# A four-part transformer block on 8 cores: when the bf16 weight copies are issued, how f is loaded, and how far the value products of the local attention run behind their scores

### Which function is being tuned?

```python
def _attn_a(X):                      # q, k, v and output 1024 wide, one head
    Q, K, V = X @ Wq.T + bq, X @ Wk.T + bk, X @ Wv.T + bv
    return softmax(causal(Q @ K.T / 32)) @ V

def _attn_b(x):                      # 16 heads of 64
    scores = causal(q @ k.T / 8)
    masked = keep_only_the_32_largest_of_each_row(scores)
    return softmax(masked) @ v  @ Wo.T + bo

def _layer(x):                       # _ffn is two of these, each with its own weights
    h = shift_token(x)
    q, k, v = split(h @ wqkv)                        # 1024 -> 3 * 512, 8 heads of 64
    q, k = rotary_xpos(l2norm(q) * qs, l2norm(k) * ksc)
    o = local_attention(q, k, v)     # 512 queries see their own and the previous 512 keys,
                                     # and no key more than 512 back
    x = x + o @ wo
    h = layernorm(shift_token(x)) * lg + lb
    a, g = split(h @ w1 + b1)                        # 1024 -> 2 * 2730
    return x + (a * gelu(g)) @ w2 + b2

x = L0_attn_a_X                                      # (8, 2048, 1024) f32
x = x + _attn_a(_layernorm(x))
x = x + _ffn(_layernorm(x))
x = x + _attn_b(_layernorm(x))
x = x + _ffn(_layernorm(x))                          # the same weights as the first _ffn
```

### What does the change do?

There are three parts. The copies of layer 0's weights are issued only when all four blocks of x have been loaded in `ln_project` (`xld` at 64), and those of layer 1's weights one by one between the w1 loads of the first `ffn`, nine in each of its first steps (`convert_piece` with k from 0 to 31). The load of `f_f` is cut in four DMAs of two 128-row chunks each, and each is issued when the MLP before has written the two outputs that free them. `pe_av` of key tile k - 2, and not k - 1, follows `pe_sims` of key tile k; the last two follow at the end of the group.

```diff
--- before.py
+++ after.py
@@ -493,7 +493,9 @@
             g.dma_start(w[i][:], dr[kind + "W" + x + "T"].rearrange(
                 "(c p) e -> p c e", p=128)).then_inc(wld[i].h, 16)
         if kind == "a":
-            convert_weights(K)
+            g.wait_ge(xld.h, xld.at(64))
+            for k in range(32):
+                convert_piece(K, 0, k)
 
     def sp_load(b):
         s = nc.sync
@@ -1041,19 +1043,23 @@
     st.close()
 
 
-def convert_weights(K):
+def convert_piece(K, li, k):
 
     g, dr = K.nc.gpsimd, K.dr
-    for li in range(2):
-        for nm in ("wqkv", "wo"):
-            done = K.sem["cv_%s%d" % (nm, li)]
-            g.dma_start(dr["c_" + nm][li], dr["f_" + nm][li]).then_inc(done.h, 16)
-        for c in range(NH1):
-            done = K.sem["cv_w1%s%d" % ("a" if c < 11 else "b", li)]
-            g.dma_start(dr["c_w1"][li, c], dr["f_w1"][li, c]).then_inc(done.h, 16)
-        for e in range(NCH):
-            done = K.sem["cv_w2%d" % li]
-            g.dma_start(dr["c_w2"][li, e], dr["f_w2"][li, e]).then_inc(done.h, 16)
+    if k == 0:
+        done = K.sem["cv_wqkv%d" % li]
+        g.dma_start(dr["c_wqkv"][li], dr["f_wqkv"][li]).then_inc(done.h, 16)
+    elif k == 1:
+        done = K.sem["cv_wo%d" % li]
+        g.dma_start(dr["c_wo"][li], dr["f_wo"][li]).then_inc(done.h, 16)
+    elif k < 2 + NH1:
+        c = k - 2
+        done = K.sem["cv_w1%s%d" % ("a" if c < 11 else "b", li)]
+        g.dma_start(dr["c_w1"][li, c], dr["f_w1"][li, c]).then_inc(done.h, 16)
+    else:
+        e = k - 2 - NH1
+        done = K.sem["cv_w2%d" % li]
+        g.dma_start(dr["c_w2"][li, e], dr["f_w2"][li, e]).then_inc(done.h, 16)
 
 
 def rotary_tables(K):
@@ -1126,7 +1132,7 @@
             at += 1
 
 
-def ffn(K, x_src, x_dst):
+def ffn(K, x_src, x_dst, convert):
 
 
 
@@ -1291,9 +1297,10 @@
         for hp in range(4):
             for k in range(n):
                 pe_sims(i, hp, k)
-                if k:
-                    pe_av(i, hp, k - 1)
+                if k >= 2:
+                    pe_av(i, hp, k - 2)
                 yield
+            pe_av(i, hp, n - 2)
             pe_av(i, hp, n - 1)
             yield
         t.wait_ge(son.h, son.at(4 * (i + 1)))
@@ -1372,7 +1379,7 @@
         s = nc.scalar
         b = block[i]
         if layer[i] == 0:
-            s.wait_ge(fld[i % 2].h, fld[i % 2].at(16 * (i // 2 + 1)))
+            s.wait_ge(fld[i % 2].h, fld[i % 2].at(64 * (i // 2 + 1)))
             if i:
                 s.wait_ge(qmm.h, qmm.at(12 * i))
             for q in range(4):
@@ -1546,7 +1553,7 @@
                             ALU.mult).then_inc(f0.h, 1)
             v.wait_ge(f0.h, f0.at(2 * i + 2))
             yield
-        v.wait_ge(fld[i % 2].h, fld[i % 2].at(16 * (i // 2 + 1)))
+        v.wait_ge(fld[i % 2].h, fld[i % 2].at(64 * (i // 2 + 1)))
         if i:
             v.wait_ge(halo.h, halo.at(4 * i))
         dve_halo(i, cin)
@@ -1629,18 +1636,18 @@
 
 
 
-    def sp_fload(i):
+    def sp_fload(i, q):
         s = nc.sync
         b = block[i]
         cols = slice(b * BL, (b + 1) * BL)
         if i >= 2:
-            s.wait_ge(bo1.h, bo1.at(8 * (i - 1)))
-        if layer[i] == 1:
+            s.wait_ge(bo1.h, bo1.at(8 * (i - 2) + 2 * q + 2))
+        if layer[i] == 1 and q == 0:
             for k in range(2):
                 s.wait_ge(sst[k].h, sst[k].at(64 * (i - 3)))
         src = x_src if layer[i] == 0 else dr["f_C"]
-        s.dma_start(f[i % 2][:, :, 1:BL + 1],
-                    src[:, cols].rearrange("(c p) t -> p c t", p=128)
+        s.dma_start(f[i % 2][:, 2 * q:2 * q + 2, 1:BL + 1],
+                    src[256 * q:256 * (q + 1), cols].rearrange("(c p) t -> p c t", p=128)
                     ).then_inc(fld[i % 2].h, 16)
 
     def sp_wload(g):
@@ -1711,8 +1718,8 @@
                 s.wait_ge(bo1.h, bo1.at(k + 1))
             dst = dr["f_C"] if li == 0 else x_dst
             s.dma_start(dst[rows, cols], ro[e % 2][:]).then_inc(sst[k % 2].h, 16)
-            if e == NCH - 1 and i + 2 < NS:
-                sp_fload(i + 2)
+            if e % 2 and i + 2 < NS:
+                sp_fload(i + 2, e // 2)
             yield
 
 
@@ -1746,6 +1753,9 @@
         for i in range(NS):
             for c in range(4, NH1):
                 pool_w1(i, c)
+                k = 9 * i + c // 2 - 2
+                if convert and c % 2 == 0 and k < 32:
+                    convert_piece(K, 1, k)
             if i + 1 < NS:
                 for c in range(4):
                     pool_w1(i + 1, c)
@@ -1765,7 +1775,8 @@
 
     def sp():
         s = nc.sync
-        sp_fload(0)
+        for q in range(4):
+            sp_fload(0, q)
         for li in range(2):
             for dst, src in ((lng, "f_lng"), (lnb, "f_lnb"), (b2, "f_b2")):
                 s.dma_start(dst[:, li, :], dr[src][li].rearrange("(a p) -> p a", p=128),
@@ -1773,7 +1784,8 @@
             s.dma_start(b1[:, li, :], dr["f_b1"][li]).then_inc(bld.h, 16)
         sp_wload(0)
         sp_wload(1)
-        sp_fload(1)
+        for q in range(4):
+            sp_fload(1, q)
         both(sp_attn, sp_mlp)
         for k in range(2):
             s.wait_ge(sst[k].h, sst[k].at(16 * 4 * NS))
@@ -1795,7 +1807,7 @@
                  (bo1, 8 * NS), (bo2, 32)):
         x.n += k
     for k in range(2):
-        fld[k].n += 64
+        fld[k].n += 256
         wql[k].n += 192
         rtr[k].n += 64 * NS
         w2l[k].n += 64 * NS
@@ -1866,9 +1878,9 @@
         build_tables(K)
         rotary_tables(K)
     attention_a(K, dr["x_fm"], x_A)
-    ffn(K, x_A, x_B)
+    ffn(K, x_A, x_B, True)
     attention_b(K, x_B, x_A)
-    ffn(K, x_A, x_out)
+    ffn(K, x_A, x_out, False)
     es.close()
     return nc
```

### Where does the old version spend its time?

How to read it: one execution, slowest core, us unless ns; L and a number is a source line. 1 busy time by engine, 2 the same in 40 slices (tenths; PEclk the granted TensorE clock), 3 DMA queues, 4 the chain that set the end, 5 groups by cost and what they waited for, 6 DMA issues and landing times. The chain is left out here.

```text
span 7227.1 us, 65414 instructions; the slowest of 8 cores (7132.2 to 7227.1 us)
## 1 busy us (share of the span) xinstructions
PE 4032.5 (56%) x19216; PEld 1655.7 (23%) x19216; DVE 3646.4 (50%) x4621; ACT 2370.8 (33%) x3328; POOL 1684.2 (23%) x1129
## 2 busy tenths in 40 slices
PE   1237468778888897412212111121036887888888
PEld 0113223333333333100000000000012333333333
DVE  2002242333322322699999999999923322332323
ACT  1112144443434423233233222232224444343441
POOL 2000000000000000256656666666510000000000
PEclk7668779888999998655555555555567998899989
DMA  7982423334443345212222222222132333443334
GB/s 125 116 107 59 124 72 117 88 116 124 135 131 107 117 141 140 64 38 55 50 49 53 55 42 49 48 54 49 36 119 64 107 101 102 134 139 119 109 114 147
DMA packets 593690, 672.02 MB, mean 93 GB/s; under 512 B 428032, under 2 KB 442368, under 8 KB 584960
## 3 DMA queue, kind: packets, MB, share of 16 engines
q0 software_dynamic: 79472, 334.66, 19.1%
q1 hardware_dynamic: 513872, 333.17, 17.7%
HBM read 565.87 MB, written 110.10 MB: 94 GB/s over the span
## 5 line engine op out<-in xcount | busy, mean ns | idle before, releaser
L1333 PE MATMUL f_pb<-f_h,f_w 128*128 128x512 bf16 x5632 | 1377.5, 403 | 105.5 <-ACT f_h L1449 40.1
L764 PE MATMUL b_ps<-b_K,b_Q 64*128 64x512 bf16 (+3 forms) x640 | 139.1, 503 | 1566.2 <-ACT b_S L840 1358.3
L916 DVE MAX8 b_top<-b_R 128x8 f32<-128x384 f32 (+15 forms) x768 | 955.4, 1290 | 0.3
L943 POOL TENSOR_SCALAR b_keep<-b_S,b_top 128x384 bf16<-128x384 f32 (+15 forms) x256 | 772.4, 3017 | 638.3 <-DVE b_top L916 577.9
L1610 DVE SCALAR_TENSOR_TENSOR f_ag<-f_pb,f_b,f_gt 128x512 bf16<-128x512 f32 x352 | 261.1, 750 | 1272.6 <-PE f_pb L1333 1272.5
L1729 POOL DMA_DIRECT2D f_w<-c_w x352 | 186.1, 529 | 2603.4 <-PE f_pb L1333 2525.5
L1333 PEld LDWEIGHTS f_pb<-f_h,f_w 128*128 128x128 bf16 x5632 | 562.0, 103 | 880.5 <-issue 359.9
L1345 PE MATMUL f_pb<-f_ag,f_w 128*128 128x512 bf16 x2816 | 676.0, 395 | 24.9 <-DMA f_w<-c_w 20.8
L909 DVE MATCH_REPLACE8 b_R<-b_top,b_R 128x128 f32<-128x128 f32 (+15 forms) x512 | 651.8, 1286 | 0.0
L946 POOL TENSOR_TENSOR b_P<-b_P,b_keep 128x384 bf16<-128x384 bf16 (+15 forms) x256 | 574.2, 2243 | 38.9 <-POOL b_keep L943 1.3
L1283 PE MATMUL f_pa<-f_wq,f_hs 128*128 128x512 bf16 x1536 | 393.4, 414 | 226.6 <-ACT f_hs L1389 155.7
(11 more groups left out here) (175 smaller groups left out, 5128.3 us busy)
## 6 DMA issues: line engine op xcount, KB each, us to landing
f_w<-c_w POOLq DMA_DIRECT2D x352, 512.0 KB, 4.0
f_w<-c_w POOLq DMA_DIRECT2D x128, 704.0 KB, 5.3
f_wq<-c_wqkv SPq DMA_DIRECT2D x48, 1024.0 KB, 6.5
c_w<-f_w POOLq DMA_DIRECT2D x44, 512.0 KB, 236.0
f_f<-x_A SPq DMA_DIRECT2D x8, 2048.0 KB, 15.1
f_C<-f_ro SPq DMA_DIRECT2D x64, 256.0 KB, 5.2
f_f<-f_C SPq DMA_DIRECT2D x8, 2048.0 KB, 16.1
f_xr<-x_A SPq DMA_DIRECT2D x64, 256.0 KB, 4.8
```

Of the source, the lines that this page charges most:

```text
L916: v.max(out=L[p][h][:, 8 * r:8 * r + 8], in_=R[p][h][:, 0:W]).then_inc(ssel.h, 1)
L943: q.tensor_scalar(keep[:, 0:W], S[g % 3][h][:, 0:W], L[p][h][:, 31:32], None, ALU.is_ge).then_inc(skp.h, 1)
L1333: done = t.matmul(psB[c % 2][:], w1[k % 4][:, sh, dc, :], h2[:, dc, :], start=(dc == 0), stop=(dc == NCH - 1))
```

### How long did it take before?

| what | value |
|---|---|
| time, median of 3 runs | 7200.85 us (7199.21 to 7281.65) |
| profiled execution, its own time | 7228.6 us |
| span of the slowest core in the profile | 7227.1 us (all cores 7132.2 to 7227.1) |
| mean granted TensorE clock, by core | 0.766 to 0.775 |
| busy PE / PEld / DVE / ACT / POOL | 56% / 23% / 50% / 33% / 23% |
| `ln_project` of `attention_a` | to 598.9 us, where the first dense scores start |
| dense attention | 598.9 us to about 839 us, where GpSimd issues the first w1 load of the first `ffn` |
| copies `c_w<-f_w` (w1 and w2, both layers) | 60 DMAs, issued from 65.0 to 94.3 us |
| `a_xt<-x_fm` and `x_A<-a_rt` in dense attention | 32 DMAs of 256 KB each, 3.9 and 3.2 us to landing |
| w1 loads `f_w<-c_w` | 352 of 512 KB, 4.0 us to landing |

### Did it help?

The edit saved 5.4% of the run time.

| | before | changed |
|---|---|---|
| median of 4 runs each | 7241.25 us (7199.21 to 7333.88) | 6841.9 us (6791.07 to 6973.64) |
| ratio of comparable runs | | 0.9459, 95% interval 0.9386 to 0.9532 |
| profiled execution, its own time | 7228.6 us | 6799.8 us |
| span of the slowest core in the profile | 7227.1 us | 6798.2 us |

What follows compares the result with a forecast made beforehand. The prediction took TensorE's waits, for x behind the weight copies and for the exponential, as the time to win: 7200 - 300 + 60 + 30 - 110 - 10 = 6870 us, with 6760 to 7010 us for 8 times in 10.

Steps and rivals of the forecast that it cites:

- the two largest terms: First projection's wait for x, about 300 us less; both ffns' value products waiting for the exponential, 110 us less.
- the value products: Both ffns: about 185 us of waits for the exponential; two tiles behind saves 110 us, some wait moving to scores.
- the wait for x: First projection: TensorE idles 311 us for blocks of x; with copies held back, about 300 us less.
- what the later copies do: Dense attention: layer 0's copies run until about 400 us, past its start near 290 us; 60 us lost.
- the contention itself: Dense attention: its 16 MB of x and output gets the small share x got for 110 us; 60 us lost.
- the copies in the first ffn: First ffn: layer 1's copies between w1 loads; the 3 MB piece and wider landing times cost 30 us.
- the f loads: Before the ffn projections: f in parts touches little of the 62.9 us wait, run through ScalarE and VectorE; 10 us saved.

### Why was the prediction right, and in which steps it was not?

The forecast was 6870 us, and 6841.9 us was measured, inside the stated range. The direction came from the two largest terms, but one of them was half of what was measured, and one cost stood in a place that the forecast did not name. That the sum still came out close is partly luck, as the last paragraph of this part shows.

**The main cause.** Two things made the kernel 5.4% faster, and within the noise they are equal in size. With the weight copies out of the way of x, the first projection lost 306 us of waiting (311 us before, 5 after) and got 115 us of a new wait at its end. With the value products two key tiles behind, the two ffns lost both the waits for the exponential (121 us in all) and some of the time at low clock (about 45 us of matmul time in each ffn, at a granted clock of 0.93 and not 0.90). Undoing the first alone gave 0.972 of the time before, undoing the second alone 0.978, and the whole change 0.946.

**Right: the wait for x.** The forecast took 300 of the 311 us away, since without copies a block of x lands sooner than TensorE is done with the one before. A block of x lands in 13.8 us now, against 95.0 us before, and 5.04 us of waiting are left.

**Wrong in mechanism: what the later copies do.** The forecast said that layer 0's copies would run on into dense attention and slow it by 60 us. Dense attention took 240.0 us on core 3 before and after. The copies held up the barrier instead: GpSimd's last copy was issued at about 222 us and landed 180.1 us later, at 402 us, the barrier opened at 404 us, and TensorE, done at 289 us, stood for 115 us. That it was the copies is shown by the kernel that issues them behind the barrier: the barrier then opened at 290 us. The forecast let dense attention start near 290 us with the copies still in flight and had no term for the barrier; in this kernel GpSimd did not get through it while its own DMAs were in flight. In the kernel before this cost nothing: its projection ended at about 598 us, and the DMA engines were no longer full from about 500 us on.

**Wrong in size: the contention itself.** In the kernel with the copies behind the barrier, dense attention took 422 to 438 us on cores 4 to 7, where it took 214 to 240 us in the changed kernel. Its first value products waited 190.59 us for the DMA transposes of the probabilities, as long as the copies ran. Between 310 and 470 us the copies moved 17.24 MB in 1024 packets, and the other queue 0.21 MB in 896. So with all 195 us of copies in this stage some 200 us were lost, about one for each that the copies ran. In the changed kernel they ran for another 113 us after the projection was done, so without the wait at the barrier an estimate is 110 us lost there, and not 60; no run shows that case. The forecast counted only x and the output as traffic of dense attention, with the share that x got beside the copies. It left out the transposes, whose packets of about 0.23 KB moved far fewer bytes. The Trainium skill, DMA: Bandwidth & Descriptors, section Queues, rings and completion order, tells of each DMA engine taking turns between queues by packets; the two counts fit that.

**Slightly too low: the copies in the first ffn.** The forecast gave them 30 us. With all copies early again the first ffn took 1753 us, with layer 1's copies in it 1796: 43 us in the median of the cores. A large part is a single wait for a w1 tile, of 10 to 25 us on the eight cores and 24.37 us on core 3. The DMA view of the changed kernel from 800 to 850 us shows it:

```profile
c_wqkv<-f_wqkv POOLq DMA_DIRECT2D x1, 3072.0 KB, 32.2
f_w<-c_w POOLq DMA_DIRECT2D x4, 512.0 KB, 30.2
```

The 3 MB copy is issued between two w1 loads of the same queue. The w1 loads around it land after 30.2 us, where the median of all w1 loads is 4.4 us, and the ring of four tiles runs dry.

**Forecast at half its size: the value products.** The forecast was 110 us for both ffns, from 185 us of waits. The waits themselves came out nearly as forecast. What the value products waited for, before and then after, in us and times:

```profile
  ACT f_P L1420: 184.8, 168
```

```profile
  ACT f_P L1427: 26.8, 26
```

With 37.2 us that moved to the scores, 121 us went. The room for it was reckoned a little wrong: the four matmuls of a group of value products take about 0.55 us in the rows below (6551.64 to 6552.19) and not 0.9 us, but with the products two tiles behind a group of scores comes in between as well. What the forecast left out is the clock. The timeline of TensorE before, in the second ffn, shows the matmuls behind some of the waits:

```profile
6539.38 0.30 PE L1248 MATMUL f_po<-f_P,f_V 128*64 128x256 bf16 x2 [1.87 <-ACT f_P L1420]
...
6540.33 3.63 PE L1333 MATMUL f_pb<-f_h,f_w 128*128 128x512 bf16 x16
...
6551.64 0.41 PE L1248 MATMUL f_po<-f_P,f_V 128*64 128x512 bf16 x2 [1.88 <-ACT f_P L1420]
...
6552.19 5.31 PE L1333 MATMUL f_pb<-f_h,f_w 128*128 128x512 bf16 x16
...
6559.10 0.35 PE L1248 MATMUL f_po<-f_P,f_V 128*64 128x384 bf16 x2 [0.23 <-ACT f_P L1420]
...
6559.55 3.63 PE L1333 MATMUL f_pb<-f_h,f_w 128*128 128x512 bf16 x16
...
6566.20 0.42 PE L1248 MATMUL f_po<-f_P,f_V 128*64 128x256 bf16 x2 [1.87 <-ACT f_P L1420]
...
6566.77 4.95 PE L1333 MATMUL f_pb<-f_h,f_w 128*128 128x512 bf16 x16
```

The same 16 matmuls take 3.63 us behind a wait of 0.23 us, and 5.31 and 4.95 us behind waits of 1.88 and 1.87 us. The granted clock is 0.69 from 6552 to 6557.5 us and 0.73 from 6566.7 to 6571.8 us, and 1.00 from 6559 to 6563.2 us: part of the longer ones ran at 1.2 and not at 2.4 GHz. Not every such wait is followed by this: the first one shown, of 1.87 us, is not, and the clock stayed at 1.00 from 6530 to 6548 us. With the products moved back alone, the second ffn of core 1 took 1849 and not 1743 us, with 44 us more of busy TensorE for the same matmuls and a granted clock of 0.91 and not 0.93. So 62 us of waits came with 44 us of slower matmuls. By the Trainium skill, TensorE: Matmul & The Clock Gate, Part 1, the throttled clock is the default and activity releases it; the rows agree in that the clock was lower where TensorE had waited more. Over the whole kernel the products' own move is worth about 0.032 of the time, 232 us give or take some 65, where 110 us had been forecast.

**Left open: the f loads.** The forecast gave them 10 us, since TensorE's wait ahead of the projections runs through ScalarE and VectorE. In the first ffn that wait is 74.5 us with f in four parts and with f whole. With f whole again and the rest as changed, the kernel took 0.9501 of the time before against 0.9459, within the intervals, so the loads are worth little, and whether it is 10 us is not shown.

**How the sum came out.** For the two ffns, the kernel with the copies early again shows what the products and the f loads save together: 1874 to 1753 us and 1865 to 1760 us, 226 us. Of these, 121 us are waits for the exponential. The slower matmuls are about 90 us: in the first ffn, on core 7, TensorE was busy for 1501.7 us before and 1457.3 us in that kernel, and in the second, on core 1, for 1504.0 us before and 1457.9 us after the change. The remaining 15 us are not assigned. With the wait for x (-306), the barrier (+115) and the spread copies (+43) this makes -374 us, against -330 us forecast and -390 us by the ratio (0.0541 of about 7200 us). The value products and f loads gave 106 us more than forecast, most of it by the clock. That outweighed the barrier, which cost 55 us more than the contention that it replaced in the sum, and the 13 us more for the spread copies. That these errors of opposite sign partly cancelled is luck.

### What carries over to other kernels?

Bulk DMAs that nothing needs soon should be kept away from the loads on the critical path, but also look at which barrier comes next behind their issue: here it opened only when they had landed. Beside DMA transposes they cost more than their bytes suggest, and a 3 MB piece in the queue of a small ring of buffers emptied the ring here; that cutting such a piece helps is likely, but no run tried it. Waits of TensorE in the middle of a matmul stream should be priced with the slower matmuls behind them, here 106 us in all for 62 us of waits.

### What did the runs show of the hardware?

- GpSimd did not come through an engine barrier while DMAs that it had issued were in flight: it stood for 181.22 us behind its last issue, and the longest landing took 180.1 us. With the copies issued behind the barrier it opened at 290 us and not at 404 us.
- Beside a stream of f32 to bf16 copies in device memory, 896 packets of the transposes' queue moved 0.21 MB while 1024 packets of the copies moved 17.24 MB, and TensorE waited 190.59 us for the first transposed blocks.
- Behind two waits of 1.9 us inside a stream of matmuls part of the next 16 ran at 1.2 GHz (5.31 and 4.95 us against 3.63 us, with a granted clock of 0.69 and 0.73 there); behind a third of the same length they did not. With such waits gone the granted clock of an ffn went from 0.90 to 0.93, and its matmuls took about 45 us less.
